# First chunk of the windowed attention: its transposes and projections moved from its own stage into the token-scoring stage before it

**Profile.** How to read it: one execution, slowest core, us unless ns; L and a number is a source line. 1 busy time by engine, 2 the same in 40 slices (tenths; PEclk the granted TensorE clock), 3 DMA queues, 4 the chain that set the end, 5 groups by cost and what they waited for, 6 DMA issues and landing times. The chain is left out here.

```text
span 2640.8 us, 45266 instructions
## 1 busy us (share of the span) xinstructions
PE 2264.9 (86%) x13293; PEld 1203.8 (46%) x13293; DVE 1669.6 (63%) x4089; ACT 1360.7 (52%) x2999; POOL 250.9 (10%) x422
## 2 busy tenths in 40 slices
PE   4569999898999968999999999999974788888768
PEld 2235555664665641333333333333343455555545
DVE  5788887635334348888888888889456344463323
ACT  2345555433234320766657666666755455555545
POOL 1011110000000001000000000000034000007201
PEclk7889999999999985999999999999986899999889
DMA  3000000020010123111111101100001000000010
GB/s 105 8 24 17 16 9 9 8 72 21 0 48 25 48 72 79 41 38 26 28 36 28 38 19 34 29 24 2 2 33 33 1 9 9 8 17 26 17 33 9
DMA packets 81981, 72.62 MB, mean 27 GB/s; under 512 B 21222, under 2 KB 79135, under 8 KB 81734
## 3 DMA queue, kind: packets, MB, share of 16 engines
q1 hardware_dynamic: 75782, 65.93, 8.5%
q0 software_dynamic: 3648, 2.15, 0.4%
q10 hardware_dynamic: 2304, 1.58, 0.2%
HBM read 50.05 MB, written 25.79 MB: 29 GB/s over the span
## 5 line engine op out<-in xcount | busy, mean ns | idle before, releaser
L1465 ACT ACTIVATE att_Pr<-att_ST 128x512 f32<-128x512 f32 (+3 forms) x1280 | 587.0, 542 | 282.1 <-ACTq L1464 268.7
L1480 DVE TENSOR_REDUCE att_mx<-att_MX 128x1 f32<-128x512 f32 x768 | 474.4, 682 | 25.7 <-DVEq L1476 24.5
L1350 PE MATMUL att_MX<-att_K,att_Q 48*128 48x512 bf16 (+3 forms) x1280 | 375.2, 362 | 49.3 <-PEq L1349 45.7
L1367 PE MATMUL att_ST<-att_Q,att_K 51*128 51x512 bf16 (+7 forms) x2560 | 396.2, 349 | 12.9 <-PEq L1365 10.9
L1387 PE MATMUL att_OV<-att_Pr,att_Vg 128*32 128x512 f32 (+3 forms) x2560 | 303.9, 547 | 0.1
L1481 DVE CUSTOM_DVE_ANT_0 att_MX<-att_MX,att_above 128x384 f32<-128x384 f32 (+3 forms) x512 | 238.2, 520 | 60.8 <-DVEq L1476 53.6
L1350 PEld LDWEIGHTS att_MX<-att_K,att_Q 48*128 48x128 bf16 x1280 | 99.7, 94 | 366.7 <-issue 345.8
L1367 PEld LDWEIGHTS att_ST<-att_Q,att_K 51*128 51x128 bf16 (+1 forms) x2560 | 149.9, 94 | 107.2 <-issue 54.6
L509 PE MATMUL mix_pF<-mix_xm,cmw_Wfk 128*128 128x512 f32 x256 | 121.0, 624 | 20.1 <-DVE mix_xm L744 10.2
L954 PE MATMUL fq_pF<-fq_fT,fq_w1T 128*128 128x512 f32 x256 | 112.3, 593 | 3.1 <-issue 1.6
L527 PE MATMUL mix_pO<-cmw_Wfv,mix_kf 128*128 128x256 f32 x512 | 112.1, 380 | 2.5 <-ACT mix_sg L580 2.5
(11 more groups left out here) (342 smaller groups left out, 3542.8 us busy)
## 6 DMA issues: line engine op xcount, KB each, us to landing
qk_pieces<-fq_piece SPq DMA_DIRECT2D x48, 256.0 KB, 3.0
att_Q<-qk_pieces SPq DMA_DIRECT2D x384, 32.0 KB, 1.8
att_K<-qk_pieces SPq DMA_DIRECT2D x336, 32.0 KB, 1.8
mix_xin<-in_x SPq DMA_DIRECT2D x8, 512.0 KB, 3.8
mix_xres<-in_x SPq DMA_DIRECT2D x8, 512.0 KB
out<-x SPq DMA_DIRECT2D x8, 512.0 KB, 2.9
hT<-in_w SPq DMA_DIRECT2D x2, 1024.0 KB, 7.5
mod_wmod<-in_L_wmod SPq DMA_DIRECT2D x1, 1536.0 KB
```

What stands on the lines that cost most here:

```text
L1350: pe.matmul(MX[:, u[0] % 3, 0:cols], Q[k, 0, mxg[1], c, p, rr * P:(rr + 1) * P], K[k, 0, mxg[1], w, p, 0:cols], start=True, stop=True).the ...
L1367: mm = pe.matmul(ST[:, 2 * p + half, r0:], K[k, part, eg[1], n // CT, p, n % CT * P:(n % CT + 1) * P], Q[k, part, eg[1], c, p, r0:], start ...
L1465: act.activation(Pr[:, e % 2, 2 * half + p, r0:], ST[:, 2 * p + half, r0:], ACT.Exp).then_inc(p_ready, 1)
L1480: return dve.tensor_reduce(best, part, AX.X, ALU.max)
```

**Starting point.**

| what | before |
|---|---|
| median of 3 runs (lowest to highest) | 2641.72 us (2639.54 to 2643.72) |
| the profiled execution: its time, its span | 2642.56 us, 2640.8 us |
| TensorE busy | 2264.9 us (86%) |
| VectorE busy | 1669.6 us (63%) |
| ScalarE busy | 1360.7 us (52%) |
| mean granted TensorE clock | 0.933 of full |
| scoring stage, from its first load issue to its last work | 1933.65 to 2028.39 us |
| windowed attention stage, its opening to the first window's transposes | 2029.19 to 2073.24 us |

**Reference program.**

```python
x = x + ga * attention(h)                       # out-projection and residual
h = _layernorm(x, axis=-1) * (1 + cb) + sb
# route: s = h . routing_token; 50 rounds of coordinate descent; top_k
a = EPS * (logk - jax.nn.logsumexp((s + b) / EPS, axis=-1, keepdims=True))
b = -jax.nn.relu(s + a)
# local attention, windows of 128, 8 heads of 64
xn = rmsnorm(h, gamma)
q = xn @ wq
k, v = jnp.split(xn @ wkv, 2, axis=-1)
attn = jax.nn.softmax(jnp.einsum('bwhid,bwhjd->bwhij', q * SCALE, k), axis=-1)
out = jnp.einsum('bwhij,bwhjd->bwhid', attn, v) @ wo
# heavy attention over the selected 256 / 512 tokens, added at their places
```

**Change tried.** One chunk's 14 units leave the opening of the attention stage. The scoring stage does them with its own four-bank PSUM tile `pu`: two transposes between the turn and the projection of chunk 5, two v units each in chunks 6 and 7, and the q and k units (8) after the projection of chunk 7. ScalarE evicts them at the places shown; both TensorE and ScalarE now wait for the loads of the attention's weights (`soon.wait`), ScalarE before its first eviction, TensorE after the first projection. `xT` and `v` become tiles that outlive the stage. The attention stage begins with the scores. The transposes read `xn` directly, without the copy by GpSimd.

```diff
--- before.py
+++ after.py
@@ -1637,6 +1637,12 @@
+def light_qk(S):
+
+    return S["hT"][:].rearrange("p a b t -> p (a b t)")[:, 0:2 * B * KG * CH].rearrange(
+        "p (m s g t) -> p m s g t", m=2, s=B, g=KG)
+
+
 def phase_route_scores(kit, S, soon):
 
 
@@ -1663,6 +1669,13 @@
         power = r.sb("power", [P, CT])
         pT = r.ps("pT", [P, KD, CH])
         pA = r.ps("pA", [P, CT, D])
+        pu = r.ps("pu", [P, 4, 512])
+        Wq, Wkv, gamma = (soon.at[n] for n in ("Wq", "Wkv", "gamma"))
+        xT, v, qk = S["xT"], S["v"], light_qk(S)
+        full, free, xT_ready = r.sem("full"), r.sem("free"), r.sem("xT_ready")
+        AHEAD = {5: [("x", 0), ("x", 1)], 6: [("v", 0), ("v", 1)], 7: [("v", 2), ("v", 3)],
+                 8: [(n, j) for n in ("q", "k") for j in range(CT)]}
+        FIRST = {5: 0, 6: 2, 7: 4, 8: 6}
         scaled, steps = r.sem("scaled"), r.sem("steps")
         a_ready, turned_a, aT_ready, a_done, a_read = (r.sem("a_ready"), r.sem("turned_a"), r.sem("aT_ready"), r.sem("a_done"),
                                                        r.sem("a_read"))
@@ -1761,16 +1774,38 @@
                         last = act.activation(xn[:, at + j, 0:D], h[:, k % 2, j], ACT.Copy, scale=rn[:, j:j + 1])
                     last.then_inc(xn_done, 1)
 
+                def evict(u, kind, j):
+                    act.wait_ge(full, u + 1)
+                    src = pu[:, u % 4]
+                    if kind == "x":
+                        last = act.activation(xT[:, j], src, ACT.Copy, scale=gamma[:, j:j + 1])
+                    elif kind == "v":
+                        last = act.activation(v[:, 0, j], src, ACT.Copy)
+                    else:
+                        last = act.activation(qk[:, "qk".index(kind), 0, j], src, ACT.Copy, scale=DH ** -0.5 if kind == "q" else 1.0)
+                    last.then_inc(free, 1)
+                    if (kind, j) == ("x", KD - 1):
+                        act.drain().then_inc(xT_ready, 1)
+
+                soon.wait(act)
                 turned(0)
                 for t in range(NK + 1):
                     if t + 1 < NK:
                         turned(t + 1)
+                    if t + 1 in (5, 6, 7):
+                        for n, one in enumerate(AHEAD[t + 1]):
+                            evict(FIRST[t + 1] + n, *one)
                     if t >= 1:
                         squares(t - 1)
                     if t < NK:
                         unit(t)
+                    if t == NK - 1:
+                        for n in range(CT):
+                            evict(FIRST[8] + n, *AHEAD[8][n])
                     if t >= 1:
                         normal(t - 1)
+                for n in range(CT, 2 * CT):
+                    evict(FIRST[8] + n, *AHEAD[8][n])
                 act.drain()
 
             @block.tensor
@@ -1791,12 +1826,40 @@
                             mm = pe.matmul(pA[:, j], aT[:, q, j * P:(j + 1) * P], Wg[:, s, q], start=(q == 0), stop=(q == KD - 1))
                     mm.then_inc(a_done, 1)
 
+                def ahead(u, kind, j):
+                    if u >= 4:
+                        pe.wait_ge(free, u - 3)
+                    out = pu[:, u % 4]
+                    if kind == "x":
+                        for n in range(CT):
+                            mm = pe.transpose(out[:, n * P:(n + 1) * P], xn[:, n, j * P:(j + 1) * P], ident[:])
+                    else:
+                        for k in range(KD):
+                            if kind == "q":
+                                w, m = Wq[:, k, j * P:(j + 1) * P], xT[:, k]
+                            elif kind == "k":
+                                w, m = Wkv[:, k, j * P:(j + 1) * P], xT[:, k]
+                            else:
+                                w, m = xT[:, k, j * P:(j + 1) * P], Wkv[:, k, HID:2 * HID]
+                            mm = pe.matmul(out, w, m, start=(k == 0), stop=(k == KD - 1))
+                    mm.then_inc(full, 1)
+
                 turn(0)
                 pe.wait_ge(scaled, 1)
                 project(0)
+                soon.wait(pe)
                 for k in range(1, NK):
                     turn(k)
+                    if k == 5:
+                        pe.wait_ge(xn_done, 1)
+                    if k == 6:
+                        pe.wait_ge(xT_ready, 1)
+                    if k in AHEAD:
+                        for n, one in enumerate(AHEAD[k]):
+                            ahead(FIRST[k] + n, *one)
                     project(k)
+                for n, one in enumerate(AHEAD[NK]):
+                    ahead(FIRST[NK] + n, *one)
 
             @block.vector
             def _(dve):
@@ -2067,11 +2130,9 @@
     with Room(nc, "lgt") as r:
         Wq, Wkv, Wo, gamma = (early.at[n] for n in ("Wq", "Wkv", "Wo", "gamma"))
         xc = r.sb("xc", [P, CT, D])
-        xT = r.sb("xT", [P, KD, CH])
-
-        qk = S["hT"][:].rearrange("p a b t -> p (a b t)")[:, 0:2 * B * KG * CH].rearrange(
-            "p (m s g t) -> p m s g t", m=2, s=B, g=KG)
-        v = r.sb("v", [P, B, CT, HID])
+        xT = S["xT"]
+
+        qk, v = light_qk(S), S["v"]
         mx = r.sb("mx", [P, 2, HB])
         den = r.sb("den", [P, 2, HB])
         Pr = r.sb("Pr", [P, 2, HB, P])
@@ -2093,7 +2154,7 @@
         PER = 3
         AHEAD = ITERS - UP * B * CT * PER
         proj = [("x", h) for h in range(KD)] + [(n, j) for n in ("q", "k", "v") for j in range(CT)]
-        SKIP = -(len(proj) + AHEAD) % 4
+        SKIP = -AHEAD % 4
 
         share = [(proj[0:2], proj[2:4]), (proj[4:6], proj[6:7]), (proj[7:9], proj[9:10]), (proj[10:12], proj[12:14])]
 
@@ -2377,7 +2438,8 @@
             def _(pool):
                 rt.pool_start(pool)
                 for n in range(B * NC):
-                    pool_chunk(pool, n // B, n % B)
+                    if n:
+                        pool_chunk(pool, n // B, n % B)
                     if n == 0:
                         pool.wait_ge(tok_in, 16 * CT)
                         for t in range(0, NT, CT):
@@ -2408,10 +2470,8 @@
                 pe.sem_inc(s_free, 2)
                 pe.sem_inc(free, 4)
                 rt.pe_start(pe, pS[:, 1, 0])
-                for u, (kind, j) in enumerate(proj):
-                    pe_unit(pe, u, 0, kind, j)
                 pe_scores(pe, 0, 0)
-                for u in range(len(proj), len(proj) + AHEAD):
+                for u in range(AHEAD):
                     pe_sum(pe, u)
                 if SKIP:
                     pe.wait_ge(free, SKIP)
@@ -2428,10 +2488,10 @@
                 act.preload_act_table_set("natural_log_exp_and_others")
                 act.sem_inc(x_free, 1)
                 act.sem_inc(p_free, 2)
-                for u, (kind, j) in enumerate(proj):
-                    act_unit(act, u, 0, kind, j)
+                act.sem_inc(evac["qk"], 1)
+                act.sem_inc(evac["v"], 1)
                 act_exp(act, 0)
-                for u in range(len(proj), len(proj) + AHEAD):
+                for u in range(AHEAD):
                     rt.act_exp(act)
                     act_log(act, u)
                 if SKIP:
@@ -2779,6 +2839,7 @@
         phase_attention(kit, S)
         S["xn"] = sb("xn", [P, NT, XW])
         S["s4"] = sb("s4", [P, R4, TT])
+        S["xT"], S["v"] = sb("xT", [P, KD, CH]), sb("v", [P, B, CT, HID])
         S["idx"] = sb("idx", [P, R4, TT], U32)
         S["idx_ready"], S["stored"] = ctx.enter_context(nc.semaphore("idx_ready")), ctx.enter_context(nc.semaphore("stored"))
         S["routed"] = [ctx.enter_context(nc.semaphore(f"routed{n}")) for n in range(R4)]
```

**Outcome.** The edit saved 0.82% of the run time.

| | before | after |
|---|---|---|
| median in one job, 4 runs each (lowest to highest) | 2641.27 us (2639.54 to 2643.72) | 2619.68 us (2619.6 to 2619.91) |
| ratio, 95% interval | | 0.9918 (0.9901 to 0.9935) |
| profiled span | 2640.8 us | 2618.2 us |

The account below looks back on a forecast made before the run. The attention stage's opening was taken as serial, VectorE and the descent waiting for TensorE. -25.9 + 1.0 + 0.5 + 3.9 + 4.6 = -15.9 us gave 2625.8 us, 8 times in 10 between 2621.5 and 2632 us.

Parts of the forecast that it names:

- the opening of the attention stage: Before the first scores: VectorE and the descent wait for TensorE's 14 units; moving these removes 25.9 us.
- the scores at the lower clock: Attention stage's start: TensorE meets the scores at its lower clock, losing about 1 us.
- The wait for the weights ahead of ScalarE's first eviction: Scoring stage's beginning: ScalarE waits for the weights until about 1942 us, everything behind is serial; 4.6 us lost.
- The middle chunks: Middle of the scoring stage: extra transposes, v units and evictions fit into existing waits; 0.5 us allowed.
- The eight evictions at the end: Scoring stage's end, ScalarE on the path: four q and four k evictions at 0.60 us cost about 3.9 us.
- the kernel after these stages only moves earlier: Everything behind the scoring stage and the attention stage's opening: only moves earlier, with no term in the sum.
- The strongest way to the other side: Chunks 5 to 7 stretched 3 us each, q and k units at lower clock: some 17 us lost, about 2643 us.

Follow-up runs that it names:

- the delay of 4.2 us: The kernel after the change, with eight small fills and drains on VectorE at the head of the attention stage; 2626.74 us, 0.994 of before.

**Why the forecast had the direction right and was too small.**

The forecast was 2625.8 us, between 2621.5 and 2632; measured were 2619.68 us, and with the same kernel in a second job 2623.99 us.

The main cause of the gain is the opening of the attention stage, and it was read rightly. There VectorE and the routing's descent had waited while TensorE did 14 units one after the other. Without them the stretch to the first window's transposes takes 18.93 us instead of 43.85, 24.9 us less; the forecast had 25.9 less 1.0 for the scores at the lower clock. With the work left out of both stages the stretch took the same 18.92 us, and the kernel 2620.39 us against 2642.98.

That the scoring stage has to pay was also right, but it pays less than was forecast: 7.1 us instead of 9.0. With the first chunk's work done in both stages that stage took 103.09 us against 95.74, and the kernel 2647.47 us against 2642.98. By its parts, with all eight profiles set side by side (the first pair is the two profiles, before and after, that came with the result; the second pair is the same two kernels, unchanged, profiled once more):

- The wait for the weights ahead of ScalarE's first eviction was forecast at 4.6 us, and that was right. In the four profiles with this wait the eviction came 8.1 to 8.3 us after the stage's first load issue, in the four without it 3.7 us. VectorE's first residual addition came 15.0 to 15.5 us after that issue with the wait and 10.3 to 11.1 us without, 4.4 us later in the mean. In the first pair of traces only 3.8 us show, since the first projection took 5.44 us after the change and 6.13 before. That goes with where the clock rose in these two executions and not with the later start: in other profiles it took 5.33 us with the early start, and 6.09 with the late one. With the waits moved to chunk 5 the stage took 99.05 us instead of 102.84 to 103.09.
- The middle chunks were forecast at 0.5 us, and the first pair shows 0.4 us. That agreement is luck. The delay is in chunk 4, ahead of any extra unit, whose projection took 6.52 us and left VectorE waiting 0.35 us. From the first residual addition to the last, the five profiles with the extra units took 65.8 to 66.5 us and the three without them 65.9 to 67.1, so no cost is seen. The forecast had also priced two v units at no more than 1.7 us; they took 3.6 us at full clock, as much as the whole gap of 3.51 us into which they were to fit. They cost nothing since VectorE did not yet need the projection behind them, and since that projection then ran at full clock: 3.62 to 3.72 us in chunks 6 and 7 in all five profiles, where without the units it took 5.37 to 6.54 us in chunk 6.
- The eight evictions at the end were forecast at 3.9 us; they took 2.9 us in the first pair, and 2.7 to 3.0 with the other profiles. The mis-sized quantity is the length of one: 0.60 us is what a row shows of a lone eviction, but four in a row take 2.02 us, 0.51 each. Those of q delay the last normalising by 1.0 us, where 1.5 were forecast; those of k add 1.9 us behind it, where 2.4 were.

So the two changed stretches give -17.8 us, where the forecast had -15.9; the second pair of profiles gives -18.6 us, and its job timed 18.0 us. The step that failed for the other 3.8 us of the first result is the sentence that the kernel after these stages only moves earlier. In that execution the windows were 5.6 us shorter, the last stage 2.6 us longer, and the part ahead of the change 1.8 us shorter, which no mechanism of the change can reach. What differs in the windows is TensorE's time at its lower clock: eight matmuls that take 3.70 us at 1.00 took 4.86 us where the granted clock had fallen to 0.50 for some microseconds, right after two stretches of 2 us in which TensorE had been busy for 1.39 and 1.09 us. At the same places of the window after the change it was busy for 1.38 and 1.10 us, and the clock stayed at 1.00. So TensorE's busy time in those 4 us does not tell the two windows apart. In eight profiles of six kernels the matmuls of the windows were busy for 354.9 to 363.3 us, and the windows took 74.0 to 75.7 us more than that in all eight, between 429.3 and 437.4 us; the instructions are the same. In the mean the windows took 433.4 us in the five profiles that enter them as after the change and 434.4 us in the three that enter them as before, a difference that such a spread hides. That the 5.6 us aren't the change's doing is shown by the unchanged kernel after in its second profile (433.79 us instead of 429.34) and by the kernel with the later waits (437.39 us, with the same attention stage). What makes the clock fall at one place in one execution and at another in the next was not found; the delay of 4.2 us moved the windows by only 1.5 us.

The Trainium skill, page "TensorE: Matmul & The Clock Gate", section "Part 1: The HAM clock gate", says that the number of matmuls of one kernel that run at the lower clock varies from run to run. The traces here agree: of one kernel, 354.9 and 358.1 us of matmul time for the same windows.

The medians of the two jobs with the kernel after are 4.3 us apart. By an estimate from that, a range had to include some 4 us to either side of the sum of -17.8 us, which gives 2619.5 to 2627.5 us from 2641.3. The forecast's low end was 4.3 us below its centre, about enough in width, but the centre was 1.9 us too high, 1.0 of them by the evictions at the end.

The strongest way to the other side, late evictions that stretch the chunks paced by VectorE and units at the lower clock, did not occur: VectorE's residual addition of the last chunk came 4.2 us late in the first pair, 3.8 of them from the stage's own opening. The k units did run partly at the lower clock (8.67 us for 16 matmuls, where the q units with 16 took 7.03), but ScalarE was busy with other work meanwhile.

**What to carry to other kernels.**

A serial prologue of a stage can be moved into the stage before it at the price of what its evictions add to that stage's last engine; look for where that engine ends, and which work of the stage was waiting anyway. Put a new wait for a load at the first use of the data, not at the head of an engine's program: here that misplaced wait costs 3.8 to 4.0 us of the scoring stage, though the medians of whole kernels, with their spread, don't show it. Where a kernel's engines pause often, one profile's stage lengths away from the change say little; compare the busy time of the same matmuls, and repeat the profile before a difference of a few microseconds is given a cause.

**What the runs showed of the hardware.**

- One unchanged kernel gave a median of 2619.68 us in one job, all four runs within 0.3 us, and 2623.99 us in another, with runs from 2619.12 to 2626.34. Whether both jobs ran on one chip is not on record. Close agreement of four runs was no sign that the number would repeat.
- The lower clock moves the total through many short episodes: one of them made a window 1.35 us longer (15.78 instead of 14.43 us). TensorE's busy time in the 4 us ahead of it was the same in the window where the clock did not fall (1.39 and 1.09 us, 1.38 and 1.10 us).
- Work put into TensorE's pauses went with a full clock in the work behind it. With two v units ahead, the projection of chunk 6 took 3.62 to 3.72 us in five profiles; without them, after a pause, it took 5.37, 6.49 and 6.54 us.
- Four evictions of 128x512 from PSUM in a row take 2.02 us on ScalarE, where a lone one takes 0.60 us; in the row each record is still 0.58 to 0.60 us long, so they overlap.
